# A graph attention layer on 8 cores: eight contiguous loads in flight, one tile per group, scores summed in PSUM, new instruction orders

**Trace summary.** How to read it: one execution, slowest core, us unless ns; L and a number is a source line. 1 busy time by engine, 2 the same in 40 slices (tenths; PEclk the granted TensorE clock), 3 DMA queues, 4 the chain that set the end, 5 groups by cost and what they waited for, 6 DMA issues and landing times.

```text
span 203.2 us, 2922 instructions; the slowest of 8 cores (195.5 to 203.2 us)
## 1 busy us (share of the span) xinstructions
PE 114.2 (56%) x561; PEld 60.5 (30%) x561; DVE 117.1 (58%) x716; ACT 82.9 (41%) x108; POOL 61.8 (30%) x76
## 2 busy tenths in 40 slices
PE   0494286094660873757549519669940600976960
PEld 0331032031220321413213203336840600964560
DVE  6356711010512684292599687798989349887620
ACT  0002770716516537073679685779220032322010
POOL 7860000000063077453604402704537714000000
PEclk9999679757896589958886985969997555597995
DMA  1948998998999999999999999992001101000101
GB/s 48 224 153 239 279 201 236 235 268 238 284 235 292 250 312 250 288 312 285 249 292 294 301 313 274 262 335 102 10 11 30 38 13 49 3 2 0 39 3 35
DMA packets 13319, 37.01 MB, mean 182 GB/s; under 512 B 2225, under 2 KB 4517, under 8 KB 13296
## 3 DMA queue, kind: packets, MB, share of 16 engines
q1 hardware_dynamic: 11760, 34.67, 59.9%
q0 software_dynamic: 1536, 2.10, 3.9%
HBM read 37.29 MB, written 0.52 MB: 186 GB/s over the span
## 4 chain that ended last, share of the span: by engine, by line
DMA 56%; DVE 13%; issue 12%; another core or an unknown queue 6%; PE 6%; SPq 2%; ACT 1%; DVEq 1%; ACTq 0%
DMA adj_sb<-adj 56%; DVE product L825 3%; PE ps_zT L613 3%; PE ps_zT L692 1%; PE ps_score L701 1%; DVE cand L868 1%; DVE diag L1062 1%; DVE stats L957 1%; SPq L427 1%; ACT gath L531 1%; DVEq L96 0%; DVE owner_w L1076 0%; DVE sc L1008 0%; ACT e_out L572 0%
## 5 line engine op out<-in xcount | busy, mean ns | idle before, releaser
L493 POOL DMA_INDIRECT gath<-x,idx x48 | 50.4, 1051 | 106.4 <-DVE idx L899 73.1
L522 ACT ACTIVATE mask<-adj_sb,minus_half 128x4096 bf16<-128x4096 int32 (+1 forms) x17 | 59.6, 3506 | 51.1 <-DMA adj_sb<-adj 51.1
L627 PE MATMUL ps_words<-mask,pack_w 128*128 128x512 bf16 (+1 forms) x136 | 42.0, 467 | 46.9 <-ACT mask L522 42.3
L627 PEld LDWEIGHTS ps_words<-mask,pack_w 128*128 128x128 bf16 x136 | 14.6, 114 | 72.7 <-issue 66.4
L613 PE MATMUL ps_words<-word_no,ones_b 128*128 128x512 bf16 x118 | 35.6, 453 | 1.1 <-DVE wa L818 1.1
L868 DVE MAX8 cand<-ps_words 128x8 f32<-128x128 f32 x64 | 15.6, 285 | 26.2 <-PE ps_words L628 26.0
L825 DVE SCALAR_TENSOR_TENSOR product<-gath,wa 128x128 f32<-128x128 f32 x96 | 23.0, 284 | 8.4 <-ACT gath L531 6.3
L957 DVE BATCH_NORM_STATS2 stats<-gath 128x6 f32<-128x128 f32 x48 | 13.4, 284 | 14.6 <-DMA gath<-x,idx 12.7
L531 ACT ACTIVATE gath<-gath,neg_mean 128x128 f32<-128x128 f32 x48 | 15.0, 388 | 12.4 <-DVEq L960 12.2
L613 PEld LDWEIGHTS ps_words<-word_no,ones_b 128*128 128x128 bf16 x118 | 13.2, 115 | 20.2 <-issue 12.6
L692 PE MATMUL ps_zT<-diag,gath 128*128 128x128 f32 x80 | 10.6, 295 | 0.1
(11 more groups left out here) (134 smaller groups left out, 146.5 us busy)
## 6 DMA issues: line engine op xcount, KB each, us to landing
adj_sb<-adj SPq DMA_DIRECT2D x64, 512.0 KB
gath<-x,idx POOLq DMA_INDIRECT x48, 5.9
x_own<-x SPq DMA_DIRECT2D x1, 512.0 KB, 9.9
out<-ob SPq DMA_DIRECT2D x2, 192.0 KB, 2.2
out<-ob SPq DMA_DIRECT2D x1, 128.0 KB
w_ext<-W SPq DMA_DIRECT2D x1, 64.0 KB, 1.8
a<-a SPq DMA_DIRECT2D x2, 0.5 KB, 2.8
```

The source lines that it names most:

```text
L493: nc.gpsimd.indirect_dma_start(gath[:, g % 2, s, :], None, x[:, :], bass.IndirectOffsetOnAxis(ap=idx[:, g % 2, s:s + 1], axis=0), bounds_c ...
L522: nc.scalar.activation(mask[:, half % BUFS, at:at + n * SEG_COLS], adj_sb[:, half % BUFS, at:at + n * SEG_COLS], ACT.Sign, bias=minus_half ...
L627: nc.tensor.matmul(bank, pack_w[:, b, :], columns[:, :, b, :], start=b == 0, stop=False)
```

**Old kernel.**

| | before |
|---|---|
| time, median of 3 runs | 207.13 us (206.10 to 207.28) |
| span of the profiled execution, slowest core | 203.2 us |
| spans of the 8 cores | 195.5 to 203.2 us |
| VectorE busy | 117.1 us (58%), 716 instructions |
| TensorE busy | 114.2 us (56%), 561 instructions |
| ScalarE busy | 82.9 us (41%), 108 instructions |
| GpSimd busy | 61.8 us (30%), 76 instructions |
| adj on the chain that ended last | 56% of the span |
| DMA queue of the loads | 11,760 packets, 34.67 MB |

**Computes.**

```python
# x: (8192, 128) f32; adj: (8192, 8192) int32, each entry 1 with probability 0.000488 (4 per row on average)
def gnn(input, W, a, adj, M):                 # THR = 1e-4, ALPHA = 0.2
    h = input @ W
    e = leaky_relu((h[:M] @ a[:128, 0])[:, None] + (h @ a[128:, 0])[None, :], negative_slope=ALPHA)
    valid = (adj[:M] > 0) & (h.sum(axis=1) != 0)[None, :]
    att = softmax(where(valid, e, -1e9), axis=1)
    att = where(valid, att, 0.0)
    L = valid.sum(axis=1)
    top = att.max(axis=1)
    attention = where(att >= THR, att, 0.0) * L[:, None]
    attention = where((top > THR)[:, None], attention, 0.0)
    return elu(h[:M] + attention @ h)

h = maximum(layernorm(x), 0.0)                # (x - mean) / sqrt(var + 1e-5), no gain or bias
return x + gnn(h, W, a, adj, 8192)
```

**Patch.** Nearly every function is rewritten. What is different:

- The host lays adj out as 64 contiguous blocks of 128 x 1,024, stacks W with the two parts of a, and lays out x_own by partitions. Up to 8 loads are in flight, into a ring of 16 buffers. W and x_own are loaded from ScalarE's queue beside adj, not ahead of it.
- A piece has 2 loads. Words are searched over 256 columns at a time (4 MAX8 a tile) instead of 128; each tile has 32 candidates, not 64.
- Each tile is its own group. The list's results and the direct scores are added in one PSUM tile by three matmuls (i, x, u in PE_ORDER).
- Mean and variance come from bn_stats and bn_aggr. The reciprocal root is three Newton steps, once for the 5 direct rows of a tile and once for its list row.
- h of the core's own rows is computed at the start, and the sum of a tile is scaled at the end.
- The filler matmuls are gone. Every gathered row has its own buffer.
- The orders name single instructions (e0*11 is eleven of e0) and interleave the steps of neighbouring tiles.
- The last piece is two pieces of one load. Half of the last tile's last candidates (8 words) are handled apart (extract_tail).

```diff
-SEG = 128
-SLOTS = 16
+SEG = 256
+LOAD = 1024
+LOADS = 64
+RING = 16
+IN_FLIGHT = 8
+BANKS = 3
 DIRECT = 5
-BUFS = 4
-IN_FLIGHT = 3
-FILL_FIRST = 22
-FILL = 6
-FILL_LAST = 20
-WORD_BANKS = 3
+LATE = 11
+TAIL = 8
...
-GROUPS = [[0, 1, 2], [3, 4, 5], [6, 7]]
...
-PIECES = [(t, 4 * h, 4) for t in range(8) for h in range(HALVES)][:-1] + [(7, 4, 2), (7, 6, 2)]
...
+PIECES = [(t, 8 * t + 2 * i, 2) for t in range(8) for i in range(4)][:-1] + [(LAST, 62, 1), (LAST, 63, 1)]
...
+DVE_ORDER = (
+    "o0*32 s0 o0*5 s1 o0*4 s2 s3 e0*11 s4 f0*5 l0*4 b0 s5 b0*3 s6 b0*7 n0 k0 n0*2 k0 n0 d0*5 s7 d0 e1 d0 "
...
+    "b6 s31 m4 n5 e7 m4 q5 e7 m4 b6 e7 b6*2 e7*3 b6*2 e7 b6 y7 e7 b6 y7 e7 y7*2 m4 y7 w4 n5 y7 w4*2 q5 "
...
         @block.sync
...
+            for k in range(LOADS):
+                if k >= RING:
+
+                    sp.wait_ge(mask_ready, piece_of(k - RING) + 1)
+                if k >= IN_FLIGHT:
+                    before_k = k - IN_FLIGHT
+                    sp.wait_ge(adj_landed[before_k % RING], 16 * (before_k // RING + 1))
+                sp.dma_start(adj_sb[:, k % RING, :], adj[k, :, :]).then_inc(adj_landed[k % RING], 16)
...
         @block.scalar
...
+            act.dma_start(w_ext[:, 0:D + 2], wx).then_inc(w_landed, 16)
+            act.dma_start(x_own[:, :, :], xo).then_inc(xo_landed, 16)
...
         @block.tensor
...
-            def keep_up(bank, n):
...
+            def first_scores(t):
+                n = slots_of(t)
+                if t:
+
+                    pe.wait_ge(owner_w_ready, t)
...
+                nc.tensor.matmul(ps_zu[:, :, 0:n], ident[:, :], first_zu[:, t, :, 0:n], start=True, stop=False)
+                yield True
+
+            def direct_scores(t):
+                pe.wait_ge(direct_ready, t + 1)
+                nc.tensor.matmul(ps_zu[:, :, 0:DIRECT], ident[:, :], direct_zu[:, t, :, :], start=False, stop=False)
+                yield True
+
+            def late_scores(t):
+                n = late_of(t)
+                pe.wait_ge(late_ready, t + 1)
+                nc.tensor.matmul(ps_zu[:, :, DIRECT:DIRECT + n], owner[:, t, :], late_zu[:, :, 0:n], start=False, stop=True
+                                 ).then_inc(zu_psum, 1)
...
         @block.vector
...
+            def root(into, var_of, n, work_at):
+
+                v, y, y2, z, half = (guess[:, work_at, k, 0:n] for k in range(5))
+                a = st.did(nc.vector.tensor_scalar(v, var_of, EPS, None, ALU.add))
+                yield a
+                st.until(a)
+                a = st.did(nc.vector.tensor_scalar(z.bitcast(I32), v.bitcast(I32), 1, None, ALU.logical_shift_right))
+                yield a
+                b = st.did(nc.vector.tensor_scalar(half, v, -0.5, None, ALU.mult))
+                yield b
+                st.until(a)
+                a = st.did(nc.vector.tensor_scalar(y.bitcast(I32), z.bitcast(I32), -1.0, float(0x5F3759DF),
+                                                   ALU.mult, ALU.add))
+                yield a
+                for i in range(3):
+                    st.until(a)
+                    a = st.did(nc.vector.tensor_tensor(y2, y, y, ALU.mult))
+                    yield a
+                    st.until(max(a, b))
+                    a = st.did(nc.vector.tensor_tensor(z, y2, half, ALU.mult))
+                    yield a
+                    st.until(a)
+                    a = st.did(nc.vector.scalar_tensor_tensor(out=y if i < 2 else into, in0=z, scalar=1.5, in1=y,
+                                                              op0=ALU.add, op1=ALU.mult))
+                    yield a
...
+            def search(p):
+                t, k, n = PIECES[p]
+                dve.wait_ge(words_ready, p + 1)
+                i = p - 4 * t
+                nc.vector.max(cand[:, t % 2, 8 * i:8 * i + 8], ps_bank[p % BANKS][:, 0:n * HALF]).then_inc(searched, 1)
+                yield True
...
+        own = np.concatenate([adj[lo:hi, lo:], adj[lo:hi, :lo]], axis=1)
+
+        loads = own.reshape(tiles, P, 4, BITS, 2, SEG // 2).transpose(0, 2, 4, 1, 3, 5)
```

More of the change, by code:

```diff
@@ L43, with follow @@
 BITS = 8
-SEG = 128
-SLOTS = 16
-DIRECT = 5
-RANKS = SLOTS - DIRECT
-WIN = P + RANKS
-HALVES = 2
-BUFS = 4
-IN_FLIGHT = 3
-FILL_FIRST = 22
-FILL = 6
-FILL_LAST = 20
-PRODUCTS = 4
-WORD_BANKS = 3
-UNIT = 4
-GROUPS = [[0, 1, 2], [3, 4, 5], [6, 7]]
-PIECES = [(t, 4 * h, 4) for t in range(8) for h in range(HALVES)][:-1] + [(7, 4, 2), (7, 6, 2)]
[L69 to L79, removed]
+SEG = 256
[4 more added lines that the diff above has]
+BANKS = 3
+DIRECT = 5
+LATE = 11
+TAIL = 8
+MOST_LATE = LATE + TAIL
+SLOTS = DIRECT + LATE + TAIL
+LAST = 7
+UNIT = 4
+PIECES = [(t, 8 * t + 2 * i, 2) for t in range(8) for i in range(4)][:-1] + [(LAST, 62, 1), (LAST, 63, 1)]
+DVE_ORDER = (
[21 rows of a table added]
+ACT_ORDER = (
[3 rows of a table added]
+PE_ORDER = (
[4 rows of a table added]
+POOL_ORDER = (
+    "o0 g0*5 l0 g1*5 l1 g2*5 l2 g3*5 l3 g4*5 l4 g5*5 l5 g6*5 l6 g7*5 l7 ")
+def follow(order, stages):
+    begun = {}
+    for word in order.split():
+        name, _, times = word.partition("*")
+        if name not in begun:
+            begun[name] = stages[name[0]](int(name[1:]))
+        for _ in range(int(times or 1)):
+            assert next(begun[name], None), f"{name} has no more instructions"
+    for name, stage in begun.items():
+        assert next(stage, None) is None, f"{name} is not finished"
 class Steps:
@@ L99, in wait @@
         self.until(self.n)
[L102 to L119, removed]
@@ L122, in gat_kernel, with late_of, slots_of, last_piece @@
-def gat_kernel(nc, x, adj, W, a, out, trow):
+def late_of(t):
+    return MOST_LATE if t == LAST else LATE
+def slots_of(t):
+    return DIRECT + late_of(t)
+def last_piece(t):
+    return 4 * t + 3
+def piece_of(load):
+    return [k <= load < k + n for _, k, n in PIECES].index(True)
+def gat_kernel(nc, x, xo, adj, wx, out, trow):
     N, D = x.shape
-    ROWS = adj.shape[0]
-    TILES = ROWS // P
+    TILES = out.shape[0] // P
     NODE_TILES = N // P
[L127 to L130, removed]
@@ L131, in gat_kernel @@
     BIAS = (2 ** BITS - 1) * N // 2
     ONE_ULP = 2 ** 23
-    MOST = max(len(g) for g in GROUPS)
-    NS = MOST * (DIRECT + 1)
+    HALF = SEG // 2
+    WIN = P + MOST_LATE
+    CANDS = 32
     x_t = x.rearrange("(t p) d -> p t d", p=P)
     out_t = out.rearrange("(t p) d -> p t d", p=P)
[L138 to L146, removed]
@@ L149, in gat_kernel @@
[L149 to L166, removed]
@@ L498, in _ @@
-            for g, tiles in enumerate(GROUPS):
-                nt = len(tiles)
-                if g >= 2:
-                    pool.wait_ge(zT_psum, g - 1)
-                for ti, t in enumerate(tiles):
-                    pool.wait_ge(idx_ready, t + 1)
-                    for k in range(DIRECT):
-                        gather(g, ti * DIRECT + k)
-                pool.wait_ge(list_ready, g + 1)
-                for l in range(nt):
-                    gather(g, nt * DIRECT + l)
+                    gath[:, t, s, :], None, x[:, :],
@@ new lines, in gather, with gather_direct, gather_list @@
+                    bass.IndirectOffsetOnAxis(ap=idx[:, t, s:s + 1], axis=0),
+                    bounds_check=last_row, oob_is_err=False).then_inc(gathered[t][s], 16)
+            def gather_direct(t):
+                pool.wait_ge(idx_ready, t + 1)
+                for s in range(DIRECT):
+                    gather(t, s)
+                    yield True
+            def gather_list(t):
+                pool.wait_ge(list_ready, t + 1)
+                gather(t, DIRECT)
+                yield True
@@ L575, in _ @@
-            act.wait_ge(pack_ready, 1)
-            follow(ACT_ORDER, {"p": sign, "b": centre_tile, "k": centre_list, "l": copy_owner, "s": exp_scores,
-                               "m": mix})
-            with act.If(must_redo(act)):
+                t, k, n = PIECES[p]
+                for i in range(k, k + n):
+                    act.wait_ge(adj_landed[i % RING], 16 * (i // RING + 1))
+                if k >= RING:
+                    act.wait_ge(words_ready, piece_of(k - RING + n - 1) + 1)
@@ new lines, in sign, with own @@
+                nc.scalar.activation(mask[:, k % RING:k % RING + n, :], adj_sb[:, k % RING:k % RING + n, :], ACT.Sign,
+                                     bias=minus_half[:, 0:1], accum_out=sgn_sum[:, p:p + 1]).then_inc(mask_ready, 1)
+                yield True
+            def own(_):
+                for u in range(2):
+                    act.wait_ge(rT_own_psum, u + 1)
+                    nc.scalar.copy(rT_own[:, u, :, :], ps_T[:, :, :]).then_inc(rT_own_ready, 1)
+                    yield True
@@ new lines, in centre, with copy_owner @@
+            def centre(t):
+                act.wait_ge(mean_ready, t + 1)
+                for s in range(DIRECT):
+                    nc.scalar.activation(gath[:, t, s, :], gath[:, t, s, :], ACT.Relu, bias=neg_mean[:, t, s:s + 1]
```

(154 more changed lines are left out.)

980 lines of the change are left out of this document (444 added, 536 removed), and 26 rows, old and new, of tables (ACT_ORDER, DVE_ORDER, PE_ORDER).

**After the run.** The changed kernel takes 1571.96 us (median of 5 runs, 1556.54 to 1572.94), against 207.13 us before (median of 5 runs, 206.10 to 208.79). The ratio is 7.59, with a 95% interval of 7.51 to 7.66. All eight cores are alike: 1528.8 to 1570.7 us.

What follows compares the result with a forecast made beforehand. VectorE, nearly full, was taken as the bound: about 158 us busy and some 6 us of waits, a span near 164 us, plus about 4 us for timed execution: 168 us, between 155 and 184. Load and tail gave about 160 us.

Steps and rivals of the forecast that it cites:

- The load and the search behind it: Load of adj: 33.5 MB at about 290 GB/s, 116 us, ending near 120 us instead of 137, followed by the tail.
- VectorE's busy time: VectorE over the whole kernel: about 1,010 records at 0.157 us each, busy for about 158 us.
- Its waits: VectorE's waits over the whole kernel: some 6 us on top of its busy time.
- 0.164 us a record covers most waits: VectorE after the last search: 226 instructions at 0.164 us, 37 us, said to cover most waits for gathers too.
- The tail: From the last search to the end: 37 us of VectorE instructions, about 40 us with the closing store.
- a pure saving of 5.31 us: Tail: the filler matmuls go, and the tail loses their 5.31 us.
- a wait of 13.15 us: Tail: the wait of 13.15 us in the middle of the chain is lost.
- The rival in the prediction: VectorE's strict order loses 6 us more per tile, load held back through mask ring: about 215 us; slower, chance 0.04.

**Why the prediction was wrong.**

**The main cause: the slow path, which the prediction took as never entered.** It counted only the fast path. The slow path costs 1,355 us, from 216 to 1,571 us, and it runs on all eight cores. With the last tile's late keys sorted without gaps, three VectorE steps more, the kernel took 217.41 us instead of 1571.96; it is called the repaired kernel below. With the branch's threshold put out of reach and nothing repaired it took 217.31 us. So the gap in the list is what sets the flag, and the flag is all that separates 217 us from 1,572. The step that failed is not a duration but a reading: the new tail keys sit at fixed ranks 11 to 18 of the last tile, the row's offset in the list counts only the keys that exist, and entries of different rows fall on each other. That could be read from the diff (`extra` sums `late_has`; the matmul takes the window at rank r), and 13 to 26 such entries per core follow from the inputs.

The fast path by itself, at 217 us, also lies far above the forecast of 168 us. What follows is on that part.

**The load and the search behind it.** The prediction had the load at about 290 GB/s, to end near 120 us, with only the tail after it. The load did about that. In the repaired kernel it ran at 319 to 334 GB/s between 20 and 80 us and at 249 and 203 GB/s in the two stretches of 20 us after, and its last block was issued at 123.9 us. What failed is the overlap: the last words were searched about 42 us later, at 165.4 us, and later than in the kernel before. The searches, with their first and last start, in the kernel before, in the repaired one, and on core 0 of the run in which the gathers, from fixed rows, were let go about a tile early:

```profile
L868 DVE MAX8 cand<-ps_words x64: 272/281/300, 28.5 to 149.0; 128x8 f32<-128x128 f32 x64
L827 DVE MAX8 cand<-ps_words x32: 300/430/434, 19.2 to 165.4; 128x8 f32<-128x256 f32 x31, 128x8 f32<-128x128 f32 x1
L829 DVE MAX8 cand<-ps_words x32: 299/432/434, 19.3 to 136.4; 128x8 f32<-128x256 f32 x31, 128x8 f32<-128x128 f32 x1
```

In the repaired kernel the queue waited 48.6 us for room in the ring, and with three loads in flight instead of eight it took 215.55 us against 217.41. So the number of loads in flight no longer sets the pace. VectorE's wait for words fell from 26.2 us before the change to 7.3 us; the wait for gathered rows took its place.

**VectorE's busy time.** The prediction had 158 us; the repaired kernel has 143.1 us on its slowest core, in 996 records against about 1,010 forecast. That step was right to 10%, on the safe side.

**Its waits.** The prediction added 6 us. The slowest core of the repaired kernel has a span of 214.7 us and 143.1 us busy, so VectorE idles for 71.6 us, 12 times as much. This is the term of the sum that was mis-sized: 168 us, less the 15 us that VectorE works less than forecast, plus 65.6 us that it waits longer, is 218.6 us, against 217.41 measured. The largest part is at the first statistics of gathered rows:

```profile
DVE stats L949 <- issue: 16.0, 4, 6.3
DVE stats L949 <- DMA work<-x,idx: 13.8, 7, 5.5
DVE cand L827 <- PE ps_words L585: 7.3, 9, 1.3
DVE idx L936 <- remote: 5.4, 2, 3.0
DVE v_out L1100 <- PE ps_out L681: 4.2, 2, 3.2
DVE stats L996 <- DMA work<-x,idx: 2.8, 2, 1.9
```

The three rows of `stats` are 32.6 us, in 13 waits; the kernel before had 14.6 us in 7. Five gathers of a tile take about 6.5 us to issue (one per 1.3 us), and the 48 gathers of this core land after a median of 6.3 us; the order has VectorE come for them sooner than that. That one tile per group makes these waits more frequent is argued from the orders, not tried. The estimate by "0.164 us a record covers most waits" carried over the density of an engine in another order, and could not see this.

With gathers from fixed rows let go about a tile early, all other work the same, the kernel took 215.40 us, but that is one die, whose engines stop while gathers are issued (last section). The cores of the other die took 183.8 to 186.3 us, these waits were gone, and the queue of the loads is no longer seen waiting for room in the ring. The die of the repaired kernel without such stops, on another chip, took 206.9 to 209.2 us. So about 23 us of the 217 hang on when the gathered rows land, and they lie ahead of the last search: it came at 136.4 us, and the 47.4 us behind it are about those of the repaired kernel (49.3 us). Even there VectorE idled for 39.8 us (a span of 183.8 less 144.0 busy). So a bound of VectorE's busy time and 6 us of waits would have missed without the gathers as well.

The Trainium skill's page "DMA: Bandwidth & Descriptors", section "Anatomy of one DMA — SWDGE (gpsimd) path", has about 2.0 us of fixed time for a DMA issued by GpSimd. The shortest here, after the loads are done, is 2.5 us, which is near it; from 20 to 80 us, beside the loads, they take 6.3 to 7.3 us, so an order has to be laid out for the loaded latency.

**The tail.** The prediction had 40 us from the last search to the end. It was 48 us: from 168.4 us to 216. It took the 226 steps of the order after the last search at 0.164 us a record; but some steps leave two records, and the trace has 260 there. 260 at that rate and the 3 us for the store make 45.6 us, an estimate that covers most of the miss. The kernel before had 54.2 us from its last search to its end, so the tail did get shorter. The lower clock has a share as well. Ten matmuls of the weighted sum, in the kernel before (granted clock 0.87 from 137 to 160 us) and in the changed one (0.50 from 180 to 200 us):

```profile
147.75 1.28 PE L692 MATMUL ps_zT<-diag,gath 128*128 128x128 f32 x10
185.15 2.47 PE L665 MATMUL ps_zT<-diag,work 128*128 128x128 f32 x10 [0.75 <-DVE diag L1050]
```

Three such groups stand on the chain of the tail; by these two rows they cost an estimated 3.6 us more than at the higher clock. The fillers that had held the clock were taken for a pure saving of 5.31 us. Putting eight small ones before each pack lifted the clock from 0.65 to 0.77 between 10 and 120 us and made the kernel slower, 226.87 us; so fillers of this form don't win the time back. What the low clock costs by itself, and what a cheaper way to hold it in the tail alone would give, was not tried.

The prediction also counted on losing a wait of 13.15 us in the kernel before. In its timeline only the last 4.9 us of that wait are a stop; for the rest ScalarE waited for matmuls that ended at 160.07 us. The sum didn't use this number.

**The rival in the prediction** (each tile losing 6 us more in a strict order, and the load held back through the ring, 215 us) had the mechanism of the fast path: VectorE's extra idle time, 65.6 us over the 6 us allowed, is 8.2 us a tile, and the queue waited 48.6 us for the ring. That its 215 us come so near to 217.41 is in part luck: 2.2 us a tile too little is made good by the 15 us of work that VectorE didn't have. It had been taken as the unlikely side, in a chance of 4% for slower, and it had nothing of the slow path.

**What to carry to other kernels.**

A kernel with a guarded slow path has two times, and a change to what the guard counts decides which one is paid. Read the guard's arithmetic first: does every item that is produced still get its own place in the last, odd-shaped tile? Then look for the waits that are hidden behind the present bottleneck. When an in-order engine stops waiting for the big load, it can meet waits that it had been too late to notice, here those for gathered rows, and the busy time of its instructions doesn't show them.

**What the runs showed of the hardware.**

On one die of a chip, an engine can stay still while GpSimd issues indirect gathers one after another, though what it waits for is done. With 48 gathers in a row (18 to 79 us on core 7) VectorE did one instruction from 40 to 80 us and TensorE and ScalarE none; VectorE went on at 81.12 us with words that TensorE had finished by 33.31. The four cores of that die took 235 to 241 us, and those of the other die 186 to 190 us with the same program. With gathers in rows of five VectorE's idle time was 3.7 to 4.6 us at each of six tiles of core 7, and ended about 1.5 us after the last gather of the row. In the repaired kernel, on another chip, such waits add up to 1.4 to 5.7 us on each core of one die, and there are none on the other die, the faster one.

The kernel before has it as well. ScalarE's wait of 13.23 us on core 6 ends with it, seen in the timeline:

```profile
158.44 1.63 PE L701 MATMUL ps_score<-w_ext,zT 128*128 128x128 f32 x6
...
162.36 0.99 POOL L493 DMA_INDIRECT gath<-x,idx  x1 [0.30 <-issue]
164.98 0.49 ACT L572 ACTIVATE e_out<-ps_score 128x384 f32<-128x384 f32 x1 [13.23 <-remote]
```

The matmuls end at 160.07 us; ScalarE starts at 164.98, 4.9 us later and 1.6 us after the last gather. On the four cores of that die this delay behind the matmuls is 3.8 to 6.7 us (of waits of 13.2 to 15.1 us in all); on core 0, of the other die, ScalarE starts 0.1 us after them, with the gathers still going on.

What holds the engines is open. In the long stop of core 7 no packet of the instruction queues moved (33.5 to 79 us), nor from 151.5 to 165 us in the kernel before, while core 0 had eight in the same stretch of the program. The Trainium skill's page "DMA: Bandwidth & Descriptors", section "Queues, rings and completion order", has row 14 of the queues as internal to the runtime, with refill among its uses, which fits the name of one of the two queues in the table. That engines ran out of instructions is not borne out: VectorE of core 7 went on at 81.12 us though no such packet had moved up to 90 us either, on cores 4 and 6 one did move inside the stretch from 33.5 to 79 us, and one did during the wait of core 7 with the gathers spaced. An engine that stands still may also simply ask for no new instructions. Why only one die is hit stays open too.
